# A gated-linear-attention layer and a ternary feed-forward layer on eight cores: sigmoids a step later, widening on another engine, masks for absolute values

## The edit

On ScalarE, the sigmoid of a gate step is issued in the next step, after the copies that belong to the transforms, not in its own step. The widening from int8 to bf16, 40 tiles in all, goes from ScalarE to GpSimd, whose stores are now put among the widenings in the order of steps. For the first two transforms, the absolute values that ScalarE wrote become a mask of the sign bit on VectorE. The schedule of these transforms is a written list where it was worked out by a loop, and on VectorE a step's transform comes before its normalising, both after the evictions of gate and up. Group 1's attention outputs rotate through three buffers where there were two.

```diff
 XF = [
-    Transform(0, 4, 4, -13, lambda t: 9.0, lambda t: 9.0, (8, 0, 0, 0, 0, 0),
-              ([-22 + 2 * c for c in range(4)], [-21 + 2 * c for c in range(4)],
-               [-20 + 2 * c for c in range(4)]), 0),
-    Transform(1, 4, 4, 5, lambda t: 2.0, lambda t: 1.7, (32, 4, 4, 3, 2, 4),
-              ([-12, -8, -4, 0], [-1, -1, 1, 2], [1, 2, 3, 4]))]
+    Transform(0, (8, 0, 0), ([-22, -20, -18, -16], [-21, -19, -17, -15], [-19, -17, -15, -14]),
+              [-13, -12, -11, -10], [-12, -10, -10, -10], [-10] * 4, -10, -5, -4, [-4] * 4),
+    Transform(1, (32, 2, 4), ([-12, -2, -1, 0], [-1, -1, 0, 2], [1, 2, 3, 4]),
+              [5, 6, 7, 8], [7, 9, 10, 11], [11, 12, 13, 14], 15, 17, 19, [19, 20, 21, 22])]
...
+def pool_us(s):
+    return 0.65 * sum(bool(j.early or j.entry and j.entry.stored) for j in jobs_of_step(s))
...
-            while len(x.t_qc) < len(x.t_q) and ab > 0 and x.t_q[len(x.t_qc)] < s:
+            while len(x.t_qc) < len(x.t_q) and pb > 0 and x.t_q[len(x.t_qc)] < s:
                 x.t_qc.append(s)
-                ab -= 1.95
+                pb -= 2.2
...
         def max_take(x, j):
             S, w = SLOTS[x.n], written[x.n]
-            v.wait_ge(s_ab, x.b_ab + j + 1)
-            own.need(w.get(x.M))
-            w[x.M] = own(v.tensor_tensor(out=S[x.M], in0=S[x.A[0]] if j == 1 else S[x.M],
-                                         in1=S[x.A[j % 2]], op=OP.max), s_mx)
+            dst = x.A[j % 2] if j else x.M
+            own.need(w.get(x.finals[j]))
+            own.need(w.get(dst))
+            w[dst] = own(v.tensor_scalar(out=S[dst].bitcast(U16), in0=S[x.finals[j]].bitcast(U16),
+                                         scalar1=0x7FFF, scalar2=None, op0=OP.bitwise_and,
+                                         op1=OP.bypass))
+            if j:
+                own.need(w[dst])
+                w[x.M] = w[dst] = own(v.tensor_tensor(out=S[x.M], in0=S[x.M], in1=S[dst],
+                                                      op=OP.max))
...
         for step in range(NSTEP):
-            beside(step)
...
             if step < NGU:
                 gate_up(step)
-            maxima(step)
+            transform(step)
+            normalise(step)
             rotate(step)
...
         def transposed(x, c):
+            if x.n and c == 0:
+                s.wait_ge(s_xq, 4)
+                s.wait_ge(s_bcc, 2)
...
-        def absolute(x, j):
-            s.wait_ge(s_fw, x.b_fw + j + 1)
-            if j >= 2:
-                s.wait_ge(s_mx, x.b_mx + max(1, j - 2))
-            s.activation(out=SLOTS[x.n][x.A[j % 2]], in_=SLOTS[x.n][x.finals[j]],
-                         func=AF.Abs).then_inc(s_ab, 1)
-
-        def widen(x, i):
-            s.wait_ge(s_q8, x.b_q + i + 1)
-            s.activation(out=XQ_DST[x.n][i], in_=int8_tile(x, i), func=AF.Copy).then_inc(s_xq, 1)
...
         for step in range(NSTEP):
-            beside_first(step)
+            beside(step)
+            if 0 < step <= NGU:
+                sigmoid(step - 1)
             for j in jobs_of_step(step):
                 if j.entry:
                     scale(j)
...
-                        s.activation(out=sig_scr[n_gate % 4][:], in_=P2[g][:, STEPS_GU[step][1], :],
-                                     func=AF.Sigmoid).then_inc(s_sig, 1)
...
+        def widen(x, i):
+            p.wait_ge(s_q8, x.b_q + i + 1)
+            p.tensor_copy(out=XQ_DST[x.n][i], in_=int8_tile(x, i)).then_inc(s_xq, 1)
...
+        for step in range(WO0, NSTEP):
+            for x in XF:
+                for i in range(x.nq):
+                    if x.t_q[i] == step:
+                        widen(x, i)
+                for c in range(CPG):
+                    if x.t_stats[c] == step:
+                        save_x1(x.n * CPG + c)
+            for x in ROT:
+                for i in range(16):
+                    if x.t_qc[i] == step:
+                        widen(x, i)
+            for j in jobs_of_step(step) if step >= -1 else []:
+                save_tile(j)
```

More of the change, by code:

```diff
@@ L255 @@
 class Transform:
[L259 to L266, removed]
-        idx, self.pairs = list(self.out), []
[L269 to L281, removed]
-        self.idx, self.spare = idx, spare
[L283 to L322, removed]
@@ L328, with __init__ @@
-XF = [
-    Transform(0, 4, 4, -13, lambda t: 9.0, lambda t: 9.0, (8, 0, 0, 0, 0, 0),
-              ([-22 + 2 * c for c in range(4)], [-21 + 2 * c for c in range(4)],
-               [-20 + 2 * c for c in range(4)]), 0),
-    Transform(1, 4, 4, 5, lambda t: 2.0, lambda t: 1.7, (32, 4, 4, 3, 2, 4),
-              ([-12, -8, -4, 0], [-1, -1, 1, 2], [1, 2, 3, 4]))]
-assert XF[0].t_end <= 0 and XF[1].t_end < FIRST_1 and STEP_SUM[1] > XF[1].t_bc + 2
+    def __init__(self, n, base, prep, t_had, t_pair, t_max, t_fold, t_col, t_bc, t_q):
+        self.n, self.nq = n, 4
+        self.b_hb, self.b_bc, self.b_q = base
+        self.t_stats, self.t_xh, self.t_tr = prep
+        self.had, self.t_pair, self.t_max = t_had, t_pair, t_max
+        self.t_fold, self.t_col, self.t_bc, self.t_q = t_fold, t_col, t_bc, t_q
+        self.out = [4, 5, 6, 7]
+        spare, self.M, self.A = 0, 1, [2, 3]
+        idx, self.pairs = list(self.out), []
+        for a, b, last in ((0, 1, 1), (2, 3, 3), (0, 2, 3), (1, 3, 3)):
+            self.pairs.append((idx[a], idx[b], spare, last))
+            idx[a], spare = spare, idx[a]
+        self.idx, self.spare = idx, spare
+        self.finals = [x for p in self.pairs[2:] for x in (p[2], p[1])]
@@ L337 @@
+XF = [
+    Transform(0, (8, 0, 0), ([-22, -20, -18, -16], [-21, -19, -17, -15], [-19, -17, -15, -14]),
+              [-13, -12, -11, -10], [-12, -10, -10, -10], [-10] * 4, -10, -5, -4, [-4] * 4),
+    Transform(1, (32, 2, 4), ([-12, -2, -1, 0], [-1, -1, 0, 2], [1, 2, 3, 4]),
+              [5, 6, 7, 8], [7, 9, 10, 11], [11, 12, 13, 14], 15, 17, 19, [19, 20, 21, 22])]
+assert XF[1].t_q[-1] + 1 < FIRST_1 and STEP_SUM[1] > XF[1].t_bc + 2
 SIG, XQ0, XQ1 = 32, 33, 37
@@ L380, in rotations @@
           Rotation(3, (112, 5, 24), range(XQ1, XQ1 + 4))]
-    mixes, spare, vb, ab = [], SIG, 0.0, 0.0
+    mixes, spare, vb, ab, pb = [], SIG, 0.0, 0.0, 0.0
     for s in range(FIRST_UP, NSTEP):
@@ L387, in rotations @@
         ab = min(ab, 0.0) + unit_us(s) - scalar_us(s)
+        pb = min(pb, 0.0) + unit_us(s) - pool_us(s)
         nt = 0
         for x in xs:
-            while len(x.t_qc) < len(x.t_q) and ab > 0 and x.t_q[len(x.t_qc)] < s:
+            while len(x.t_qc) < len(x.t_q) and pb > 0 and x.t_q[len(x.t_qc)] < s:
                 x.t_qc.append(s)
-                ab -= 1.95
+                pb -= 2.2
             while (len(x.t_had) < len(x.tiles) and nt < 3 and ab > 0
@@ L680, in build @@
     s_hb, s_hbe = SEM("had_bank_done"), SEM("had_bank_evacuated")
-    s_fw, s_ab, s_mx = SEM("butterfly_final"), SEM("abs_done"), SEM("max_taken")
     s_mix = [SEM(f"inputs_mixed{g}") for g in range(2)]
@@ L1462, in wo_stats @@
             v.wait_ge(s_we, 16 * G + u + 1)
-            a = a_t[ci % 2 if G else ci]
+            a = a_t[ci % 3 if G else ci]
             own(v.bn_stats(out=bstw[:, ci, 6 * cb:6 * cb + 6], in_=a[:, cb * 512:(cb + 1) * 512]))
@@ L1535, in butterfly @@
         def butterfly(x, p):
-            sa, sb, sp, quads, final = x.pairs[p]
+            sa, sb, sp, quads = x.pairs[p]
             S, w = SLOTS[x.n], written[x.n]
@@ L1540, in butterfly @@
                 own.need(w.get(slot))
-            w[sp] = own(v.tensor_tensor(out=S[sp], in0=S[sa], in1=S[sb], op=OP.add),
-                        s_fw if final else None)
+            w[sp] = own(v.tensor_tensor(out=S[sp], in0=S[sa], in1=S[sb], op=OP.add))
             own.need(w[sp])
-            w[sb] = own(v.tensor_tensor(out=S[sb], in0=S[sa], in1=S[sb], op=OP.subtract),
-                        s_fw if final else None)
+            w[sb] = own(v.tensor_tensor(out=S[sb], in0=S[sa], in1=S[sb], op=OP.subtract))
             w[sa] = w[sb]
@@ L1694, in final_sum, with normalise @@
                                     in1=x1_t[g][c][:, h * 1024:(h + 1) * 1024], op=OP.add), s_fo)
-        def beside(step):
+        def normalise(step):
             for x in XF:
@@ L1706, in beside, with transform @@
                         xhat(x, c)
+        def transform(step):
+            for x in XF:
                 for p in range(len(x.pairs)):
@@ L1709, in beside @@
                         butterfly(x, p)
+                for j in range(x.nq):
+                    if x.t_max[j] == step:
+                        max_take(x, j)
                 if step == x.t_fold:
@@ L1715, in beside @@
                     bcast_copy(x, 0)
-                if step == x.t_bc + 1:
-                    bcast_copy(x, 1)
                 for i in range(x.nq):
@@ L1720, in beside @@
                         quantise(x, i)
+                if step == x.t_bc + 1:
+                    bcast_copy(x, 1)
         def rotate(step):
@@ L1736, in rotate @@
             mix(step)
```

(58 more changed lines are left out.)

## The program it belongs to

```python
def fwht(x): ...                     # normalised Walsh-Hadamard transform, last axis
def act_quant(x):                    # per token
    scale = 127.0 / clip(max(abs(x), -1), EPS)
    return clip(round(x * scale), -128, 127) / scale
def weight_quant(w):                 # ternary
    scale = clip(mean(abs(w)), EPS)
    return clip(round(w / scale), -1, 1) * scale
def h_bitlinear(x, w):
    return einsum('bsh,oh->bso', act_quant(fwht(x)), weight_quant(w))

x = x + layernorm(attention(layernorm(x)))       # chunked gated linear attention, 8 heads, D = 2048
h = layernorm(x)
gate, up = h_bitlinear(h, w_gate), h_bitlinear(h, w_up)      # 2048 -> 8192
x = x + layernorm(h_bitlinear(silu(gate) * up, w_down))      # 8192 -> 2048
```

## The kernel as it stood

| | before |
|---|---|
| median of 3 runs | 2209.26 us (2208.75 to 2210.97) |
| profiled execution, its own time | 2210.1 us |
| its span on the slowest core | 2208.6 us |
| TensorE busy | 2081.0 us, 94% |
| VectorE busy | 1294.9 us, 59% |
| ScalarE busy | 1202.8 us, 54% |
| GpSimd busy | 91.3 us, 4% |

### One profiled run, no edit

The page is one execution under the profiler, slowest core; times in us unless marked ns, Lnnn a source line. Parts: engine busy times, 40 slices in busy tenths (PEclk is TensorE's granted clock), DMA queues, the critical chain, the costliest instruction groups (busy, mean ns, idle before and its releaser), DMA issues.

```text
span 2208.6 us, 30482 instructions; the slowest of 8 cores (2198.6 to 2208.6 us)
## 1 busy us (share of the span) xinstructions
PE 2081.0 (94%) x10264; PEld 972.6 (44%) x10264; DVE 1294.9 (59%) x1838; ACT 1202.8 (54%) x1308; POOL 91.3 (4%) x156
## 2 busy tenths in 40 slices
PE   4889999999889988999999999999998999999998
PEld 2444445555434443444444444444443444444443
DVE  4656053555635857554444668779977898584002
ACT  3643674443535577887776455554755676763000
POOL 1000000000000001000000000000001011110000
PEclk9999999999999999999999999999999999999999
DMA  8779699979967278899888889888967698884223
GB/s 283 229 216 284 195 237 261 228 203 198 222 152 208 79 247 287 300 341 334 305 302 296 293 309 326 305 312 280 329 221 248 226 326 281 281 300 134 77 77 115
DMA packets 95781, 543.69 MB, mean 246 GB/s; under 512 B 11341, under 2 KB 11597, under 8 KB 41358
## 3 DMA queue, kind: packets, MB, share of 16 engines
q1 hardware_dynamic: 62574, 441.23, 59.2%
q0 software_dynamic: 14768, 67.22, 13.4%
q10 hardware_dynamic: 18288, 33.30, 5.0%
HBM read 533.41 MB, written 41.94 MB: 261 GB/s over the span
## 4 chain that ended last, share of the span: by engine, by line
PE 78%; DVE 8%; issue 5%; DMA 5%; ACT 4%; DVEq 0%; ACTq 0%; SPq 0%; POOLq 0%
PE ps L1161 34%; PE ps L1169 19%; PE ps L925 4%; PE ps L946 4%; PE ps L1030 3%; PE ps L891 3%; PE ps L866 2%; PE ps L816 2%; PE ps L903 2%; PE ps L1090 1%; DMA wfb<-wut 1%; DMA wq_s<-wq 1%; PE ps L1103 1%; DMA xin<-x_pre 1%; ACT xT L1846 1%
## 5 line engine op out<-in xcount | busy, mean ns | idle before, releaser
L1161 PE MATMUL ps<-xq,tq 128*128 128x512 bf16 x4096 | 898.5, 381 | 2.0 <-DVE tq L1509 1.9
L1161 PEld LDWEIGHTS ps<-xq,tq 128*128 128x128 fp8e4 x4096 | 401.2, 98 | 490.3 <-issue 14.5
L2022 ACT ACTIVATE wfb<-wfb,is_col 128x2048 int8<-128x2048 f32 x192 | 382.8, 1997 | 131.0 <-DMA wfb<-wut 97.3
L1169 PE MATMUL ps<-tq,P 128*128 128x512 fp8e4 x1920 | 423.4, 381 | 3.9 <-DMA tq<-tern_d 3.7
L1823 ACT ACTIVATE wfb<-wfb 128x2048 f32<-128x2048 f32 x173 | 329.4, 1905 | 136.7 <-DMA wfb<-wdt 57.7
L1169 PEld LDWEIGHTS ps<-tq,P 128*128 128x128 bf16 x1920 | 188.0, 98 | 233.4 <-issue 9.4
L1509 DVE TENSOR_SCALAR tq<-wfb 128x2048 fp8e4<-128x2048 int8 x177 | 215.9, 1221 | 59.3 <-ACT wfb L2022 59.0
L1767 DVE TENSOR_TENSOR P<-ps,bc_g 128x512 f16<-128x512 f32 x128 | 88.0, 687 | 130.4 <-PE ps L1161 130.4
L2135 ACT ACTIVATE sig_scr<-P 128x512 f16<-128x512 f16 x128 | 78.5, 622 | 154.7 <-DVE P L1767 151.9
L1774 DVE SCALAR_TENSOR_TENSOR P<-ps,s,P 128x512 f16<-128x512 f32 x128 | 95.0, 748 | 94.0 <-PE ps L1161 93.6
L1030 PE MATMUL ps<-wo_s,P_T 128*128 128x512 bf16 x512 | 116.1, 387 | 3.5 <-DVE P_T L1352 2.1
(11 more groups left out here) (225 smaller groups left out, 2081.4 us busy)
## 6 DMA issues: line engine op xcount, KB each, us to landing
wfb<-wgt SPq DMA_DIRECT2D x128, 1024.0 KB, 8.9
wfb<-wut SPq DMA_DIRECT2D x128, 1024.0 KB, 9.9
wfb<-wdt SPq DMA_DIRECT2D x128, 1024.0 KB, 8.4
tq<-tern_d ACTq DMA_DIRECT2D x79, 256.0 KB, 2.9
tern_d<-tq POOLq DMA_DIRECT2D x49, 256.0 KB, 7.6
tern_gu<-tq POOLq DMA_DIRECT2D x48, 256.0 KB, 7.7
tq<-tern_gu ACTq DMA_DIRECT2D x48, 256.0 KB, 6.5
xin<-x_pre SPq DMA_DIRECT2D x8, 1024.0 KB, 8.5
```

The costliest lines, as they stand in the source:

```text
L1161: mm = t.matmul(out=ps[k % 4][:, 0:512], lhsT=tq[e.slot][:, j, :], rhs=xq[g][:, j, :], start=(j == 0), stop=(j == 15))
L1169: mm = t.matmul(out=ps[bank][:, 0:512], lhsT=XQ_DST[2 + g][k4][:, kk * 512 + tok * 128: kk * 512 + tok * 128 + 128], rhs=w[:, kk * 512:(kk ...
L2022: s.activation(out=w.bitcast(I8T)[:, 0:D], in_=w, func=AF.Copy, scale=is_col[:, m:m + 1]).then_inc(s_wsc, 1)
```

## Timing with the edit

Change in run time: +1.6%.

The changed kernel takes 2244.56 us against 2209.15 us of the kernel before (medians of 6 runs each); the ratio is 1.0156, 95% interval 1.0141 to 1.0172. It is 35 us slower. In some executions the cores of one die run slowed whatever the kernel; the comparisons leave these out, so a median of all runs can lie above the times compared.

What follows compares the result with a forecast made beforehand. TensorE was taken to set the time, so only its idle time could be won. The gains summed to about 13 us, less 1 us for transfers: 12 us, giving 2197 us, range 2182 to 2216 us.

Steps and rivals of the forecast that it cites:

- TensorE bounds the kernel, and idle time at two places can be won: TensorE busy 94% of the span; idle about 22 us from 700 to 1000 us, and 14.5 us lost from 1600 to 1750.
- Moving 32 later widenings off ScalarE gives 1 to 3 us: From 1600 to 1750 us, Hadamard tiles wait 9.5 us in all for ScalarE; relieving it should give 1 to 3 us.
- The strongest way to the other side: Down projection's approach: GpSimd widenings and VectorE slow each other, weights come late; 40 at 0.6 us, about 2221 us; slower 0.24.
- Sigmoids a step later give 4 to 6 us: Output projection to gate: group 1's transposes wait 8.0 us for a ScalarE copy behind a sigmoid; shrinks by 4 to 6 us.
- The first transform ahead of group 1, and masks, give 4 to 5 us: From 700 to 1000 us: reordering, and VectorE masks for eight ScalarE passes, take about half the waits for maxima, 4 to 5 us.
- Clock regained gives 2 us: Between output and gate projection, where the clock falls to 0.91 for one 40 us stretch, regained clock gives 2 us.
- Transfers take 1 us back, as TensorE waits for weights: Transfers run at 0.93 to 1.00 of their share from 920 to 1100 us; earlier TensorE may wait for weights, 1 us back.

## Review

### Why the prediction was wrong

**The main cause of the measured outcome** is the move of the 32 widenings of the down projection's inputs to GpSimd. A cast there and VectorE's quantising or clamping hold one another up, and VectorE had no room for it. With those 32 alone put back on ScalarE the changed kernel took 2211.2 us, not 2244.6 (0.22% over the kernel before, not 1.56%). With those 32 alone moved, the kernel before took 2239.6 us against 2206.9. Blocking alone is enough: 32 casts of the same size whose results nobody uses, put on GpSimd beside the kernel that widens on ScalarE, took it from 2211.2 to 2248.2 us; there the held-up quantising made ScalarE's widenings late, and with them the loads of weights behind them. Beside a cast the quantising took 3.97 us instead of 2.28 and the clamp 2.91 instead of 1.22, each 1.69 us longer, while an eviction that reads PSUM kept its 0.75 us. How much of the changed kernel's loss came through VectorE's own lateness, and how much through the casts that it held up in turn, was not separated. On core 0 VectorE was busy 62.9 of the 65 us from 1735 to 1800 us before the change; 1.69 us more at a time had nowhere to go, TensorE waited for late clamps and late tiles, and the down stage grew from 463.1 to 491.1 us on that core.

The trace agrees with the Trainium skill, "SBUF — State Buffer", section "SBUF: two separate sides": VectorE and GpSimd share one pair of ports to SBUF as an exclusive lock, held for the whole instruction, and a VectorE instruction in a mode that uses both ports needs it, as does one with two SBUF inputs beside a GpSimd instruction that reads SBUF. The added 1.69 us is nearly the 1.89 us of a whole cast, and statistics that read one tile in SBUF kept their 0.64 us beside a cast. The Trainium skill also says, in "Perfetto Trace Analysis", section "Optimizing Scalar/DVE Operations", that offloading between these two engines might not help. The work here came from ScalarE, and the 30 to 33 us lost show that moving work from there to GpSimd might not help either.

Point by point:

- *TensorE bounds the kernel, and idle time at two places can be won.* Right: with the sigmoids alone moved, 10 to 14 us of it were won.
- *Moving 32 later widenings off ScalarE gives 1 to 3 us.* This step failed and decided the result: it cost 30 to 33 us. The prediction looked at the engine that is relieved, by the waits of TensorE's Hadamard tiles for ScalarE, and in its sum not at the engine beside which the work is put. Even the wait that it priced did not shrink: with the 32 alone moved it was 7.2 us on core 0, where it had been 7.0. Its length for an undisturbed cast, 2 us from a smaller one, was right (1.89). Its own window from 1600 to 1750 us had VectorE busy 116 of 150 us, the fullest engine behind TensorE.
- *The strongest way to the other side: widenings on GpSimd and VectorE's work slow one another ahead of the down projection.* This was the right mechanism, and it was held too unlikely and priced too low: 0.6 us lost for each of 40 casts is 24 us. Of the 40, the 8 of the first transforms cost nothing measurable (with 40 back 2210.2 us, with 32 back 2211.2), and the other 32 cost 1.0 us each (32.6 / 32, from the run that moved them alone).
- *Sigmoids a step later give 4 to 6 us.* Right in kind and too small. Alone they gave 10 to 14 us: the wait of group 1's transposes for ScalarE, the one that was priced, fell by 3.7 us, from 8.0 to 4.3, and the rest came later, up to the first down matmul. There on core 0 the wait for the folded maxima of the first down input fell from 3.9 to 1.3 us and that of the Hadamard tiles for ScalarE from 7.0 to 5.0. Behind the longest of the latter the granted clock, from 1640 to 1660 us, was 0.91 instead of 0.83 of the 2.4 GHz level, and the next 16 matmuls took 4.7 us instead of 6.3.
- *The first transform ahead of group 1, and masks, give 4 to 5 us.* This failed too. With all widenings on ScalarE and the rest as changed, the kernel took 2210.2 us, 0.16% over the kernel before, though late sigmoids alone make it 10 to 14 us faster; the order, the masks and the third buffer for group 1's attention outputs together thus cost some 13 to 17 us, if the parts add up. The masks are as short as expected, 0.70 us against 1.90 on ScalarE. That the order is at fault is read from the trace, and was not run by itself. Three chunks of group 1, not two, stand behind the quantising, and group 1's transposes then wait 6.0 us for VectorE instead of 0.8; group 0's, earlier, wait 6.9 instead of 4.6. The wait for the first fold, 4.5 us, is gone, but the broadcast of the first maximum waits 7.0 us instead of 0.2, since the columns of the maximum come behind statistics and clamps that wait for ScalarE. So the waits for the maxima of the first two transforms did not halve: they went from 9.6 to 11.9 us on core 0.
- *Clock regained gives 2 us.* It did not come: on core 0 the granted clock from 780 to 800 us is 0.77 of the 2.4 GHz level, where it was 0.83, with TensorE busy 9.8 of the 20 us instead of 14.9.
- *Transfers take 1 us back, as TensorE waits for weights.* No wait of that kind grew: the wait of the down matmuls for stored weights, 4.5 us on core 0 before, is not among TensorE's waits after.

The range, 2182 to 2216 us, would have held the median of every kernel here that kept the 32 widenings on ScalarE and had no casts added: 2196 to 2211 us.

### What to carry to other kernels

An engine with 4% busy time is not free capacity. Before work goes to GpSimd, count what VectorE does in the same stretch: here each quantising (two inputs in SBUF) and each clamp could be held up for nearly a whole cast. If VectorE is full in that stretch, the critical path grows by what is held up. In a change of several parts, price each by the engine that takes the work on, and run each alone; here a reordering of the sigmoids on ScalarE was worth 10 to 14 us, and two other parts took back more than that.

### What the runs showed of the hardware that was not expected

The holding up goes by the cast and is equal for unlike instructions: mostly +1.69 us on a clamp of 1.22 us and on a quantising of 2.28 us, and less (3.12 us for the quantising) where the cast had begun well before. It goes both ways, since the casts grew from 1.89 to 2.88 us or more. It spares some instructions: an eviction from PSUM kept 0.75 us and statistics of one SBUF tile 0.64 us beside a cast. It doesn't depend on the data or the tile: casts of a constant into a tile that nobody reads made the same quantising take the same 3.07 us in the mean.
